# Two places of a fused gated block: when the gate weight's thirds are prepared, and how the attention's last query and probabilities are staged

## The diff under test

In the feed-forward's front, the second and the third part of the gate weight are dequantised, turned and copied earlier: the second dequantisation stands ahead of the reduction `amn` of the largest value, the third behind it, and their turns and high copies stand around the first two blocks of x and not behind the first products. In the attention, the last expert's query is picked and its bias added tile by tile, the relative scores of the second tile go to bank 1, and the last mask is made behind the keys. Both tiles' probabilities are turned before either is multiplied with the values. The remainder of the third group of `w2` is taken by GpSimd behind the first context, not by VectorE, and one high copy of `w1` moves behind the exponentials.

```diff
@@ -283,6 +283,7 @@
 
             return ap.bitcast(dtype).rearrange("p (n two) -> p n two", two=2)[:, :, 0]
 
+        REL_BANKS = (6, 1)
         QUERY_BANKS = (1, 2, 3, 0, 5, 1, 2, 0)
 
         def query(e):
@@ -507,6 +508,9 @@
             pool.wait_ge(e_hi, EF // 4 + 1)
             nc.gpsimd.tensor_tensor(w1l[:, 0, SECOND_HALF], w1[:, 0, SECOND_HALF], w1h[:, 0, SECOND_HALF].bitcast(F32), ALU.subtract)\
                 .then_inc(e_low, 1)
+            pool.wait_ge(m_cE, 1)
+            pool.wait_ge(e_hi, 3)
+            nc.gpsimd.tensor_tensor(w2l[:, 8:12], w2[:, 8:12], w2h[:, 8:12].bitcast(F32), ALU.subtract).then_inc(e_low, 1)
             for t in range(TB):
                 pow_half(rs2[:, 0, t:t + 1], ve2[:, 0, t:t + 1], n_var, t + 1, tail_rstd)
 
@@ -673,9 +677,10 @@
                                                     ALU.mult, ALU.max, dst))
 
 
+            gate_weight_value(1)
             dve.wait_ge(a_rstd2, 4)
             nc.vector.tensor_tensor_reduce(amn[:], amc[:], rs[:], 1.0, 0.0, ALU.mult, ALU.max, pmax[:, 0:1]).then_inc(mx_part, 1)
-            gate_weight_value(1)
+            gate_weight_value(2)
             scale_of(sx[:, 0:1], 1, 7, 0, ones[:], 1.0 / QMAX)
             after()
             then(nc.vector.reciprocal(sx[:, 1:2], sx[:, 0:1]))
@@ -704,7 +709,6 @@
             weight_low(1, 0, 1, WG_BANK[0])
             x_low(0)
             x_low(1)
-            gate_weight_value(2)
             x_quant(2)
             x_quant(3)
 
@@ -949,15 +953,21 @@
             gating([ps[:, 4, EA * t:EA * t + EA] for t in range(TB)], EA, top, tidx, tif, td, te, tden, gj, hot, ghot, G, None,
                    m_log, m_d, m_e, m_gate, first_query=True)
 
-            for e in range(1, EA):
+            for e in range(1, EA - 1):
                 dve.wait_ge(m_qmm, e + 1)
                 dve.wait_ge(m_mask, e)
                 dve.wait_ge(m_qsel, e)
                 nc.vector.copy_predicated(qsel, mask[:, e].bitcast(U16), query(e).unsqueeze(1).to_broadcast([P, 2, S])).then_inc(m_qsel, 1)
-            dve.wait_ge(m_qsel, EA)
-            dve.wait_ge(m_qbmm, 1)
-            for j in range(2):
-                nc.vector.tensor_tensor(qT[:, j, :], qsel[:, j, :], bank2(5)[:, j, :], ALU.add).then_inc(m_qT, 1)
+            dve.wait_ge(m_qmm, EA)
+            dve.wait_ge(m_mask, EA - 1)
+            dve.wait_ge(m_qsel, EA - 1)
+            for t in range(TB):
+                q = slice(t * P, (t + 1) * P)
+                nc.vector.copy_predicated(qsel[:, :, q], mask[:, EA - 1, :, q].bitcast(U16),
+                                          query(EA - 1)[:, q].unsqueeze(1).to_broadcast([P, 2, P])).then_inc(m_qsel, 1)
+                dve.wait_ge(m_qsel, EA + t)
+                dve.wait_ge(m_qbmm, 1)
+                nc.vector.tensor_tensor(qT[:, :, q], qsel[:, :, q], bank2(5)[:, :, q], ALU.add).then_inc(m_qT, 1)
 
             def w1_low(k):
                 dve.wait_ge(e_hi, EF // 4 + k + 1)
@@ -974,7 +984,6 @@
             dve.wait_ge(m_kvmm, 2)
             nc.vector.tensor_tensor(val, ps[:, 0, 0:2 * HD].rearrange("p (k h) -> p k h", k=2),
                                     vb[:].unsqueeze(1).to_broadcast([P, 2, HD]), ALU.add).then_inc(m_v, 1)
-            w2_low(2)
 
             for t in range(TB):
                 dve.wait_ge(m_smm, t + 1)
@@ -1122,6 +1131,7 @@
                 nc.scalar.copy(wTh[:, 1, :, 256 * h:256 * h + 256], bank2(WG_BANK[h])).then_inc(w_hi, 1)
 
             gate_weight_high(0)
+            gate_weight_high(1)
 
             def x_high(b):
                 act.wait_ge(f_turned, b + 1)
@@ -1136,11 +1146,10 @@
 
             x_high(0)
             x_high(1)
-            gate_weight_high(1)
+            gate_weight_high(2)
             g_out(0, 0)
             x_high(2)
             x_high(3)
-            gate_weight_high(2)
             g_out(0, 1)
             for m in range(2, KF):
                 g_out(0, m)
@@ -1267,32 +1276,39 @@
             nc.scalar.copy(mTh[:], mT).then_inc(q_hi, 1)
             act.wait_ge(m_d, 1)
             nc.scalar.activation(te, td, ACT.Exp).then_inc(m_e, 1)
-            for i, e in enumerate(MASK_ORDER):
+            def mask_copy(i):
                 act.wait_ge(m_maskmm, i + 1)
-                nc.scalar.copy(mask[:, e], bank2(6 + i % 2)).then_inc(m_mask, 1)
+                nc.scalar.copy(mask[:, MASK_ORDER[i]], bank2(6 + i % 2)).then_inc(m_mask, 1)
+
+            for i in range(EA - 1):
+                mask_copy(i)
                 if i == 3:
                     act.wait_ge(m_hturn, 1)
                     nc.scalar.copy(hotT[0:EA, :], ps[0:EA, 4, :]).then_inc(m_hT, 1)
-            act.wait_ge(m_hturn, 2)
-            nc.scalar.copy(GT[0:EA, :], ps[0:EA, 4, 0:S]).then_inc(m_hT, 1)
             for t in range(TB):
                 act.wait_ge(m_rmm, t + 1)
-                nc.scalar.copy(R[:, t], ps[:, 6 + t, 0:2 * RELW].rearrange("p (j c) -> p j c", j=2)).then_inc(m_r, 1)
+                nc.scalar.copy(R[:, t], ps[:, REL_BANKS[t], 0:2 * RELW].rearrange("p (j c) -> p j c", j=2)).then_inc(m_r, 1)
             act.wait_ge(m_r, TB)
             act.wait_ge(z_dma, 64)
             skew_out(act, 1)
             act.wait_ge(m_kvmm, 1)
             nc.scalar.activation(kT, ps[:, 3, 0:S], ACT.Identity, bias=kb[:]).then_inc(m_k, 1)
+            mask_copy(EA - 1)
+            act.wait_ge(m_hturn, 2)
+            nc.scalar.copy(GT[0:EA, :], ps[0:EA, 4, 0:S]).then_inc(m_hT, 1)
             act.wait_ge(m_rout[1], 16)
             skew_in(act, 1)
-            for k in range(KD):
+            def first_weight_high(k):
                 nc.scalar.copy(w1h[:, k, SECOND_HALF], w1[:, k, SECOND_HALF]).then_inc(e_hi, 1)
+
+            first_weight_high(0)
             for t in range(TB):
                 for j in range(2):
                     n = 2 * t + j
                     act.wait_ge(m_nmax, n + 1)
                     nc.scalar.activation(pm[:, j, t, :], pm[:, j, t, :], ACT.Exp, scale=-1.0, bias=mnm[:, n:n + 1],
                                          accum_out=mz[:, n:n + 1]).then_inc(m_exp, 1)
+            first_weight_high(1)
             for t in range(TB):
                 act.wait_ge(m_pturn, t + 1)
                 nc.scalar.copy(pmT[:, :, :, t * P:(t + 1) * P], bank(6 + t).rearrange("p (k j q) -> p k j q", k=TB, j=2)).then_inc(m_pT, 1)
@@ -1452,6 +1468,8 @@
             warm(2, 0)
             largest(1, 1, 0, 7)
             warm(3, 0)
+            pe.wait_ge(w_deq0, 2)
+            weight_turn(wg, 1, WG_BANK[1])
 
             def f_turn(b):
                 pe.wait_ge(f_q, TB * b + TB)
@@ -1479,8 +1497,8 @@
 
             f_turn(0)
             f_turn(1)
-            pe.wait_ge(w_deq0, 2)
-            weight_turn(wg, 1, WG_BANK[1])
+            pe.wait_ge(w_deq0, 3)
+            weight_turn(wg, 2, WG_BANK[2])
 
             for n, (w_, x_, waited, value) in enumerate(((wTh, xqh, f_hi, 2), (wTl, xqh, w_lo, 1), (wTh, xql, f_lo, 2))):
                 pe.wait_ge(waited, value)
@@ -1489,8 +1507,6 @@
                              skip_group_check=True)
             ins.then_inc(g_mm, 1)
             g_product(0, 1)
-            pe.wait_ge(w_deq0, 3)
-            weight_turn(wg, 2, WG_BANK[2])
             f_turn(2)
             f_turn(3)
             for m in range(2, KF):
@@ -1694,28 +1710,29 @@
             pe.wait_ge(m_qsel, 5)
             mm(bank(5), qbh[:], hotT[0:EA, :], start=True, stop=False)
             mm(bank(5), qbl[:], hotT[0:EA, :], start=False, stop=True).then_inc(m_qbmm, 1)
-            m_masks(EA - 1)
-            pe.wait_ge(m_gate, 2)
-            for t in range(TB):
-                ins = nc.tensor.transpose(ps[0:EA, 4, t * P:t * P + P], G[:, t, :], ident[:])
-            ins.then_inc(m_hturn, 1)
             keys = lambda k: mm(ps[:, 3, 0:S], kw[:, k, :], mT[:, k, :], start=(k == 0), stop=(k == 1), skip_group_check=True)
             pe.wait_ge(m_rel, 1 + TB)
-            for t in range(TB):
-                pe.wait_ge(m_mask, EA - 1 + t)
+            pe.wait_ge(m_mask, EA - 1)
+            for t in range(TB):
+                pe.wait_ge(m_qT, t + 1)
                 for j in range(2):
-                    pe.wait_ge(m_qT, j + 1)
-                    ins = mm(ps[:, 6 + t, j * RELW:(j + 1) * RELW], qT[:, j, t * P:(t + 1) * P], relx[:, t, :],
+                    ins = mm(ps[:, REL_BANKS[t], j * RELW:(j + 1) * RELW], qT[:, j, t * P:(t + 1) * P], relx[:, t, :],
                              start=True, stop=True, skip_group_check=True)
                 ins.then_inc(m_rmm, 1)
             keys(0)
             keys(1).then_inc(m_kvmm, 1)
+            m_masks(EA - 1)
+            pe.wait_ge(m_gate, 2)
+            for t in range(TB):
+                ins = nc.tensor.transpose(ps[0:EA, 4, t * P:t * P + P], G[:, t, :], ident[:])
+            ins.then_inc(m_hturn, 1)
             for t in range(TB):
                 for k in range(KD):
                     ins = mm(ps[:, 0, t * HD:(t + 1) * HD], mT[:, k, t * P:(t + 1) * P], vw[:, k, :],
```

(26 more changed lines are left out.)

## The computation

```python
x = x + tanh(g_xattn[0]) * L0_xattn(layernorm(x), ctx)      # one linear map and a mean
x = x + tanh(g_ffn[0]) * L0_ffn(layernorm(x))
x = x + tanh(g_xattn[1]) * L1_xattn(ctx, layernorm(x))      # softmax attention
x = x + tanh(g_ffn[1]) * L1_ffn(layernorm(x))

def L0_ffn(x):                                 # weights 768x256, 4 bits in blocks of 32
    x = act_qdq(x)                             # round(x / s) * s, s = max|x| / 32767
    up = act_qdq(x @ lpbq_dequant(w_up).T)
    gate = act_qdq(x @ lpbq_dequant(w_gate).T)
    sig = fixed_qdq_u16(sigmoid(gate))
    o = act_qdq(act_qdq(gate * sig) * up)
    return o @ lpbq_dequant(w_down).T

def moa(x):                                    # first half of L1_ffn, 256 rows, 8 experts, 2 chosen
    gates = topk_gates(x @ gate_w, 2)
    q = (einsum('bsd,edh->bseh', x, q_w) + q_b) * HD ** -0.5
    k, v = x @ k_w + k_b, x @ v_w + v_b
    scores = einsum('bqeh,bkh->beqk', q, k) + rel(q)   # rel: q @ rel_table.T, read along diagonals
    ctx = einsum('beqk,bkh->bqeh', softmax(scores), v)
    return einsum('bqeh,ehd,bqe->bqd', ctx, o_w, gates) + einsum('bqe,ed->bqd', gates, o_b)
# then a mixture of 16 experts with 2 chosen, h = relu(x @ w1 + b1), h @ w2 + b2
```

## The kernel as it stood

| | before |
|---|---|
| time, median of 3 runs | 231.49 us (230.67 to 233.18) |
| the profiled execution's own time | 232.58 us |
| its span, slowest core (of 224.9 to 230.8) | 230.8 us |
| granted TensorE clock, mean of that core | 0.96 |
| TensorE matmuls busy | 203.9 us (88%) |
| VectorE busy | 187.2 us (81%) |
| ScalarE busy | 140.3 us (61%) |
| GpSimd busy | 122.7 us (53%) |
| chain that ended last, shares | TensorE 43%, VectorE 30%, ScalarE 12%, DMA 7% |

### Its profile

How to read it: one execution, slowest core, us unless ns; L and a number is a source line. 1 busy time by engine, 2 the same in 40 slices (tenths; PEclk the granted TensorE clock), 3 DMA queues, 4 the chain that set the end, 5 groups by cost and what they waited for, 6 DMA issues and landing times.

```text
span 230.8 us, 3494 instructions; the slowest of 8 cores (224.9 to 230.8 us)
## 1 busy us (share of the span) xinstructions
PE 203.9 (88%) x1214; PEld 176.6 (76%) x1214; DVE 187.2 (81%) x400; ACT 140.3 (61%) x260; POOL 122.7 (53%) x136
## 2 busy tenths in 40 slices
PE   3889999797999999999997178998999689999994
PEld 3779689675788787888886077887988568899993
DVE  0489999869999757999999899678789458788765
ACT  2137859256578746999997799753453521076560
POOL 6167838200067003999992898182599500465551
PEclk9999997999999999999999869999999958999998
DMA  5897383000000004000008998000002300000001
GB/s 110 231 344 258 133 262 119 3 0 0 0 3 1 0 0 94 0 0 0 0 3 266 251 300 275 3 0 1 0 3 68 68 0 3 0 0 3 1 0 45
DMA packets 7248, 16.44 MB, mean 71 GB/s; under 512 B 2296, under 2 KB 4928, under 8 KB 6720
## 3 DMA queue, kind: packets, MB, share of 16 engines
q1 hardware_dynamic: 6384, 15.83, 23.2%
q10 hardware_dynamic: 848, 0.40, 0.7%
HBM read 15.18 MB, written 1.05 MB: 70 GB/s over the span
## 4 chain that ended last, share of the span: by engine, by line
PE 43%; DVE 30%; ACT 12%; DMA 7%; issue 6%; POOL 1%; DVEq 0%; SPq 0%; POOLq 0%
PE ps L1327 12%; PE ps L1340 5%; DVE gbuf L773 5%; PE ps L1363 5%; DVE amx L699 4%; DMA ubuf<-in_L_xattn_WT 4%; ACT ps L1227 3%; DVE amx L756 3%; PE ps L1599 2%; DVE sigbuf L767 2%; DMA skew<-gbuf 2%; PE ps L1785 2%; PE ps L1790 2%; PE ps L1786 2%; ACT sigbuf L1199 2%
## 5 line engine op out<-in xcount | busy, mean ns | idle before, releaser
L1340 PE MATMUL ps<-ones,ident 128*128 128x128 f32 x270 | 41.1, 308 | 15.0 <-DVE amx L819 6.8
L1340 PEld LDWEIGHTS ps<-ones,ident 128*128 128x128 f32 x270 | 37.8, 219 | 17.2 <-DVE amx L819 7.7
L1327 PE MATMUL ps<-xqh,wTh 128*128 128x512 f32 x94 | 37.5, 399 | 0.0
L1327 PE MATMUL ps<-xql,wTh 128*128 128x512 f32 x94 | 36.7, 390 | 0.0
L1327 PE MATMUL ps<-xqh,wTl 128*128 128x512 f32 x94 | 36.6, 389 | 0.0
L452 POOL TENSOR_SCALAR gbuf<-gbuf,sg 128x512 f32<-128x512 f32 x20 | 23.4, 1194 | 16.2 <-DVE gbuf L778 16.2
L1327 PEld LDWEIGHTS ps<-xql,wTh 128*128 128x128 f32 x94 | 17.6, 188 | 3.8
L1327 PEld LDWEIGHTS ps<-xqh,wTl 128*128 128x128 f32 x94 | 17.7, 188 | 3.4
L1327 PEld LDWEIGHTS ps<-xqh,wTh 128*128 128x128 f32 x94 | 17.7, 188 | 3.4
L1135 ACT COPY gbuf<-ps 128x512 f32<-128x512 f32 x24 | 14.0, 591 | 8.9 <-PE ps L1327 8.7
L699 DVE TENSOR_REDUCE amx<-gbuf 128x1 f32<-128x512 f32 x24 | 15.2, 679 | 4.4 <-ACT gbuf L1135 4.4
(11 more groups left out here) (340 smaller groups left out, 546.3 us busy)
## 6 DMA issues: line engine op xcount, KB each, us to landing
xwbuf<-in_L_ffn_ff_w SPq DMA_DIRECT2D x2, 2048.0 KB, 20.0
x<-in_x SPq DMA_DIRECT2D x4, 512.0 KB, 10.5
ubuf<-in_ctxT SPq DMA_DIRECT2D x2, 1024.0 KB, 14.3
xwbuf<-in_L_ffn_q_w SPq DMA_DIRECT2D x1, 1024.0 KB, 5.5
xwbuf<-in_L_ffn_o_w SPq DMA_DIRECT2D x1, 1024.0 KB, 10.0
gbuf<-in_L_ffn_w_gate SPq DMA_DIRECT2D x1, 768.0 KB, 16.6
ubuf<-in_L_ffn_w_up SPq DMA_DIRECT2D x1, 768.0 KB, 5.6
ubuf<-in_L_ffn_w_down SPq DMA_DIRECT2D x1, 768.0 KB, 7.4
```

What stands on the lines that cost most here:

```text
L1327: ins = mm(out_, w[w_], v[v_], start=start and n == 0, stop=stop and n == 2, skip_group_check=True)
L1340: mm(ps[:, bank_, 0:P], ident[:], ones[:], start=True, stop=True, skip_group_check=True)
```

## Forecast, written ahead of the run

Matmuls were taken to bound the feed-forward's front, while standing still for VectorE. Front -1.7 us and attention -0.2 us took 231.5 us to about 229.6 us, range 228.3 to 231.3 us.

## On the chip

Change in run time: -1.5%.

| | before | after |
|---|---|---|
| time, median | 230.99 us (6 runs, 230.36 to 233.18) | 227.47 us (6 runs, 226.86 to 228.42) |
| ratio | | 0.985 (95% interval 0.9822 to 0.9877) |
| the profiled execution's own time | 232.58 us | 228.42 us |
| spans of the 8 cores | 224.9 to 230.8 us | 222.5 to 226.3 us |

The change makes the kernel faster by 1.5%, or 3.5 us between the medians. The forecast was 1.9 us. Of the later experiments, the one with the probability turns alone had a lower clock on four of its eight cores for most of the run, so it is read on the other four.

What follows compares the result with a forecast made beforehand.

Steps and rivals of the forecast that it cites:

- That TensorE stands still 1.93 us for VectorE, and that the change removes this: Gated feed-forward's front: TensorE waits 1.93 us for VectorE's late remainder of x; early turns and copies remove the wait.
- The gain was kept, as forecast: Behind the front: VectorE's backlog moves with TensorE's gapless stream, so the front's gain of about 1.7 us is kept.
- That TensorE runs without gaps up to the end of the gate products: Feed-forward's front, behind the removed wait: TensorE runs without gaps until the gate products end; no separate size.
- The price of 0.22 us for the dequantisation ahead of the largest value: Front: one 0.69 us dequantisation ahead of the largest value has 0.47 us idle time to hide in, costing about 0.22 us.
- The term of the front: Feed-forward's front: the removed TensorE wait against the earlier dequantisation, -1.93 + 0.22, about -1.7 us.
- In the attention tail little moves: Attention tail: -0.1 us from tile-by-tile scores, -0.1 us from both probability turns first, 0 from the GpSimd remainder.
- -0.1 us for turning both tiles' probabilities first: Attention tail: removes VectorE's 0.47 us wait but puts some 0.35 us before the first attend; -0.1 us.
- The pick of the last query tile by tile, -0.1 us by the forecast,: Attention's relative scores: first tile leaves some 0.25 us sooner, the second, which the end waits for, hardly; -0.1 us.
- The strongest way to the other side: Front and attention: another VectorE wait replaces the product gap, costs of 0.22 and 0.35 us remain; about 232.2 us, no own chance.

## Afterwards

### Why the prediction was right in direction and too small in size

The forecast was 1.9 us of gain and the measured one is 3.5 us. The main cause of the measured outcome is the earlier preparation of the gate weight's second and third parts, which takes a wait and one turn out of TensorE's stream: the stretch from the largest value of x to the end of the gate products fell from 44.98 to 45.63 us, by core, to 42.33 to 42.36 us. With these parts moved forward and nothing else changed, the time was 0.9832 of the one before (0.9757 to 0.9908).

- **That TensorE stands still 1.93 us for VectorE, and that the change removes this** was right. The gain was kept, as forecast: from the end of the gate products to the attention's relative scores it takes 86.80 us before and 86.80 us with only the weight's parts moved. That TensorE runs without gaps up to the end of the gate products was not right: ahead of the last turn of x it waits 0.47 to 0.48 us for VectorE after the change, and 0.48 to 0.50 us before, on the cores at full clock.
- **The price of 0.22 us for the dequantisation ahead of the largest value** was nearly right. From GpSimd's last `rs` (the last scales of x's rows) to that reduction it took 0.85 us before and 1.01 to 1.02 us after, on all eight cores, so 0.16 us.
- **The term of the front was mis-sized; this is the step that failed.** I counted -1.93 + 0.22 = -1.7 us and took only the idle time. The turn of the last third also left the stream of TensorE: from the start of that turn to the start of x's next turn it took 0.44 us (49.02 to 49.46 on core 5) before. The runs show that such time counts nearly in full: with 0.89 us of idle matmuls put back in that place, the stretch grew from 42.35 to 43.22 us. On the cores at full clock the stretch fell by 2.65 us, of which 2.52 us lie between the first gate product and the third turn of x (7.28 us before, 4.76 us after). They are the turn and the wait, if the wait is counted from where the next instruction would have started. On core 0 the last matmul ahead of it starts at 51.04, the next could follow 0.23 us later, and the turn of x starts at 53.36: 2.09 us, and not the 1.93 us that the profile draws behind the matmul's end. With the turn, 0.44 + 2.09 = 2.53 us. The first gate product also comes 0.11 us sooner behind the largest value (4.00 us before, 3.89 us after).
- **The clock was left out.** On four of the eight cores, before, the granted clock fell behind the 1.93 us wait to its lower level, 1.2 of 2.4 GHz, and the stretch was 0.62 us longer there. I had read only the slowest core, core 5, where it did not fall in this place. With the wait filled by idle matmuls, no core's clock fell and no core took the step. The Trainium skill (TensorE: Matmul & The Clock Gate, "HAM oscillation — how this bites in real kernels") says that a TensorE that waits for its next data can be throttled again and then begins its next work cold. The trace agrees with the first half and not with the second: on core 0 the first gate matmuls behind the wait still ran at full clock (53.87 and 54.09, 0.22 us apart), and one started every 0.43 us from 54.36 on. What this was worth in the kernel's time is not shown. The slowest of eight cores sets the time, and in the two profiled executions with the fall on half the cores, the kernel before and the one with only the attention changed, the slowest core was one without it.
- **"In the attention tail little moves", with -0.1 us for turning both tiles' probabilities first**, was mis-sized as well. I took VectorE's 0.47 us wait for the limit and expected the first product with the values to come 0.35 us late. Both were read on core 5, whose granted clock was 0.50 between 186 and 191 us: there a turn took 1.06 us and a product with the values 2.08 us, on core 1 at full clock 0.60 and 1.03 to 1.13 us, and VectorE's 0.47 us wait stands on no other core. What bound the second tile's sum was TensorE's 32 output products. Before, 1.03 us of the second product with the values stood in front of 28 of them; after, it runs while VectorE builds the first context. With only the order of the turns changed, the time from the first tile's sum to the second's fell from 3.36 to 2.79 us, and the first sum came no later (9.90 to 10.10 us behind the second tile's maximum, before 9.92 to 10.31 us at full clock). The second turn fits into a wait of 0.45 us for ScalarE's copy.
- **The pick of the last query tile by tile, -0.1 us by the forecast,** gave nothing. From the end of the gate products to ScalarE's copy of the first tile's relative scores it took 87.72 us before and 87.68 us after (forecast 0.25 us sooner), and to the copy of the second tile's 88.37 and 88.42 us. VectorE's first addition still waited 0.29 us for the bias product, so the first tile could not leave earlier.
- **The strongest way to the other side** did not happen: no other wait of VectorE took the place of the one removed. Its terms, 0.22 and 0.35 us, give 232.1 us; the rest of its 232.2 us had no term.

By steps, the front gives 2.65 - 0.16, about 2.5 us, or 3.1 us on a core whose clock fell, and the turns 0.6 us. Together that is 3.1 to 3.7 us, which the measured 3.5 us fits if the way through DRAM is left aside.

That way stays open. The two transfers behind the second tile's relative scores took between 4.9 and 7.7 us on the eight cores before, and 5.25 to 7.0 us after. With only the weight's parts moved they took 5.25 to 6.6 us, and with only the attention changed 5.9 to 7.3 us. The medians are higher in the two traces with the new pick, but the kernel before with its wait filled, which has the old pick, has the highest, 7.1 us (5.6 to 7.9). One execution of each can't tell an effect of the pick from chance. Core 5 of the kernel before, its slowest, ran part of its tail at half clock behind a long such transfer. I can't say that the change prevents it: with the weight's parts moved and idle matmuls in the turn's place one core still did so, and with the wait filled two did.

Open too is the very end. From the second tile's sum to the end it took 31.36 to 31.46 us in every trace without the tile-by-tile pick and the GpSimd remainder, but up to 31.8 us on some cores in the two traces with them. The engines keep their times there, and the last store to DRAM takes up to 0.4 us longer; no run shows why.

### What to carry to other kernels

Where TensorE's stream is the limit, count two things for a piece of work that is moved out of it: the wait that ends, from where the next instruction could have started, and the time that the piece takes in the stream. Look for the place to put it where TensorE waits anyway, and check that place for its length: a turn of 0.60 us and one of 0.66 us fitted here into the waits for a largest value and for a copy. Read the granted clock on every core beside each wait of TensorE, not only on the slowest one: here a wait of 1.9 us on all cores cost half of them 0.6 us more. And check it on the core whose rows price a term, since a row at half clock gives nearly twice the duration (2.08 us for 1.03 to 1.13 us).

### What the runs showed of the hardware that was not expected

- The same instructions with the same 1.93 us wait gave two outcomes, by core: the clock fell on 4 of 8 cores in the kernel before, on 4 of 8, other ones in part, with only the attention changed, and on 2 of the 4 cores read with only the probability turns changed. The step was nearly the same each time (45.60 to 45.67 us against 44.97 to 45.01 us). With the wait filled or removed it fell on none of 8 in each of four profiles (the wait filled; only the weight's parts moved, with and without idle matmuls in the turn's place; the whole change). The Trainium skill (TensorE: Matmul & The Clock Gate, "What's actually happening") says that the number of cold matmuls at a kernel's start varies between runs of the same kernel. The traces show a variation of this kind in the middle of a kernel, between the cores of one run.
- A call of the idle float32 matmul on 128 columns is two instructions: 4 calls gave 8 and held TensorE 0.89 us, and 15 calls gave 30 and 3.35 us, 0.22 us for each call.
